# A vision-transformer block with expert-choice routing: the routing's maxima found in rows of a score tile

**Trace summary.** How to read it: one execution, slowest core, us unless ns; L and a number is a source line. 1 busy time by engine, 2 the same in 40 slices (tenths; PEclk the granted TensorE clock), 3 DMA queues, 4 the chain that set the end, 5 groups by cost and what they waited for, 6 DMA issues and landing times. The chain is left out here.

```text
span 2239.1 us, 56659 instructions
## 1 busy us (share of the span) xinstructions
PE 1943.1 (87%) x13675; PEld 1624.3 (73%) x13675; DVE 2046.2 (91%) x10229; ACT 1171.2 (52%) x4012; POOL 1360.2 (61%) x2146
## 2 busy tenths in 40 slices
PE   3577899898989888999888898998989999888888
PEld 2455777777877777787777777777777777777677
DVE  1899999999999999999999999999999999999910
ACT  1344555555555555555555555555555555555532
POOL 3244666666666666666776666667566666766552
PEclk8677987999898889988898999998799898989765
DMA  9544224444332344443234444332444433340000
GB/s 136 73 55 58 39 38 55 62 62 52 53 49 42 53 62 62 55 54 47 42 52 62 62 61 52 46 52 39 62 62 60 53 46 44 47 62 13 5 4 8
DMA packets 152724, 113.92 MB, mean 51 GB/s; under 512 B 13562, under 2 KB 148072, under 8 KB 152392
## 3 DMA queue, kind: packets, MB, share of 16 engines
q1 hardware_dynamic: 152392, 110.30, 36.4%
HBM read 90.98 MB, written 6.49 MB: 44 GB/s over the span
## 5 line engine op out<-in xcount | busy, mean ns | idle before, releaser
L696 DVE MATCH_REPLACE8 left<-top,left 128x198 f32<-128x198 f32 x2400 | 816.0, 347 | 2.6 <-issue 2.5
L686 DVE MAX8 top<-left 128x8 f32<-128x198 f32 x2400 | 740.7, 350 | 2.4 <-issue 1.3
L624 POOL TENSOR_TENSOR prob<-left,ex 128x198 f32<-128x198 f32 x800 | 477.4, 606 | 410.4 <-DVE left L696 320.3
L1311 PE MATMUL pT<-ident,prob 128*99 128x128 f32 x1600 | 371.9, 319 | 91.5 <-POOL prob L624 91.2
L1005 ACT ACTIVATE ex<-pS,nmax 128x198 f32<-128x198 f32 x800 | 296.3, 423 | 202.7 <-DVE left L696 176.2
L1311 PEld LDWEIGHTS pT<-ident,prob 128*99 128x99 f32 x1600 | 245.5, 187 | 187.7 <-POOL prob L624 113.2
L997 ACT ACTIVATE nmax<-top 128x2 f32<-128x2 f32 (+1 forms) x384 | 78.9, 205 | 538.7 <-issue 509.4
L1024 PE MATMUL pA<-tokWT,X 126*99 126x128 f32 (+1 forms) x1280 | 291.4, 365 | 31.0 <-DMA X<-in_x_dram 31.0
L1062 PE MATMUL pS<-KT,QM 128*128 128x198 f32 x1024 | 255.7, 379 | 50.3 <-ACT ex L1005 50.3
L1024 PEld LDWEIGHTS pA<-tokWT,X 126*99 126x99 f32 (+1 forms) x1280 | 269.3, 282 | 31.8 <-DMA X<-in_x_dram 17.6
L686 DVE MAX8 top<-pS 128x8 f32<-128x198 f32 x800 | 249.0, 353 | 39.2 <-issue 38.7
(11 more groups left out here) (170 smaller groups left out, 3375.9 us busy)
## 6 DMA issues: line engine op xcount, KB each, us to landing
X<-in_x_dram SPq DMA_DIRECT2D x192, 150.1 KB
X<-in_x_dram SPq DMA_DIRECT2D x192, 149.3 KB
X<-in_x_dram SPq DMA_DIRECT2D x192, 148.5 KB
HR<-Hs SPq DMA_DIRECT2D x32, 198.0 KB
out_dram<-Y SPq DMA_DIRECT2D x32, 198.0 KB
QM<-QT SPq DMA_DIRECT2D x248, 24.8 KB, 1.9
PT<-in_L_tok_W_dram SPq DMA_DIRECT2D x1, 294.0 KB, 2.9
PT<-in_L_ffn_b_dram SPq DMA_DIRECT2D x6, 8.0 KB
```

Source lines behind the costliest of these rows:

```text
L624: pool.tensor_tensor(prob[:, q.buf, :], left[:, q.buf, :], ex[:, q.buf, :], ALU.mult) \
L686: dve.max(top[:, q.t, at:at + 8], src).then_inc(top_found[r], 1)
L696: dve.match_replace(left[:, q.buf, :], what, src, TAKEN).then_inc(taken[r], 1)
L1311: ins = pe.transpose(pT[m.bank][0:LC, at:at + 128], prob[:, m.buf, LC * c:LC * c + LC], ident[:, :])
```

**Old kernel.**

| | before |
|---|---|
| median of three runs | 2237.28 us |
| the profiled execution's own time | 2240.99 us |
| span of the profile, first to last instruction | 2239.1 us |
| VectorE (DVE) busy | 2046.2 us, 91% |
| TensorE (PE) busy | 1943.1 us, 87% |
| GpSimd (POOL) busy | 1360.2 us, 61% |
| ScalarE (ACT) busy | 1171.2 us, 52% |
| mean granted TensorE clock | 0.87 |

**Task.**

```python
h = concat([cls_tok, tokenised(x)], axis=1)              # 64 x 198 x 128
# attention: topk of the scores, softmax over these alone
attn = einsum('bhle,bhse->bhls', Q, K) / scale           # 64 x 8 x 198 x 198
topv, top_idx = top_k(attn, 26)
attn_w = zeros_like(attn).at[bi, hi, li, top_idx].set(softmax(topv))
h = h + einsum('bhls,bhse->bhle', attn_w, V) @ Wo.T + bo
# experts choose tokens
affinity = softmax(einsum('bsd,de->bse', ln(h), gate_weight), axis=-1).transpose(0, 2, 1)   # 64 x 16 x 198
gating, index = top_k(affinity, 24)
x_e = gelu(x_in @ w1 + b1) @ w2 + b2                     # x_in: the chosen tokens
out = h + scatter_add(gating * x_e, index)
```

**Change tried.** The tail tile has 96 rows that matter (two images, 8 heads, 6 queries). Before, it held 128 rows, 8 queries per head. Now rows 0 to 31 of it are left for the affinities, and the 96 follow. The two images' tail scores accumulate in one bank by two matmuls with 128 columns, zero outside the image's own. TensorE then transposes the affinities over the first 32 rows of that bank. The four rounds of the tile so find the routing's maxima in the same instruction; only FIND_INDEX8 stays of the routing's own, run for 32 rows after the tail tile's MAX8 in each of three rounds. The tail tile moves from place 0 to index 8 of the group, in a unit with tile 7. The copy to `affT` is gone, the indices are cast one unit earlier, and `found` and `take` no longer call `settle`. The last two groups, which have no score tile beside them, are routed by `route_alone`.

```diff
-    TILES = [("tail", 0, 0)]
+    TILES = []
     for i in range(G):
         TILES += [("full", i, h) for h in range(H)]
+        TILES += [("tail", 0, 0)] if i == 0 else []
         TILES += [("half", i, h) for h in range(H // 2)]
+    TAIL = TILES.index(("tail", 0, 0))
+    ROUTE = slice(0, G * NX)
...
+            def find(g, r, src):
+                if r == 0:
+                    dve.wait_ge(routed, g)
+                else:
+                    dve.wait_ge(route_step, 3 * g + r)
+                dve.max_index(idxu[:, 8 * r:8 * r + 8], top[ROUTE, TAIL, 8 * r:8 * r + 8], src) \
+                   .then_inc(route_step, 1)
+            def settle_routes(g):
+                dve.wait_ge(route_step, 3 * g + 3)
+                dve.wait_ge(spread_made, g)
+                dve.wait_ge(routeT_done, g)
+                dve.tensor_copy(chosen[:, :], idxu[:, :]).then_inc(routed, 1)
...
             def found(q, r):
-                settle(dve, q.n + 1 + q.t % 2, q.n + 1, q.n - NB + 1)
                 if r == 0:
                     dve.wait_ge(scored, q.n + 1 + q.t % 2)
                     dve.wait_ge(gathered, past(2 * q.group - (q.t < FIRST)))
+                    if q.t in (TAIL - 1, TAIL) and q.group >= 2:
+                        dve.wait_ge(affT_done, q.group - 1)
+                        dve.wait_ge(routeT_done, q.group - 2)
...
             def take(q, r):
-                settle(dve, q.n + 1, q.n - NB + 1)
                 dve.wait_ge(top_found[r], q.n + 1)
+                if q.t == TAIL and q.group >= 2 and r < 3:
+                    dve.wait_ge(route_step, 3 * (q.group - 2) + r + 1)
...
-                    dve.max_index(idxu[:, 8 * r:8 * r + 8], m, affT[:, r, :]).then_inc(route_step, 1)
-                    if r < 2:
-                        dve.match_replace(affT[:, r + 1, :], m, affT[:, r, :], NEG).then_inc(route_step, 1)
...
-                    dve.max(route[:, 1, 8 * r:8 * r + 8], affT[:, r, :]).then_inc(route_step, 1)
...
+                        if TAIL in ts and tiles and s.runs(3):
+                            q = s.tile(TAIL)
+                            if r < 3:
+                                dve.wait_ge(top_found[r], q.n + 1)
+                                find(s.group(3), r, pS[q.bank][ROUTE, q.cols] if r == 0 else left[ROUTE, q.buf, :])
+                            else:
+                                settle_routes(s.group(3))
+                        elif TAIL in ts and r == 0 and s.runs(3):
+                            route_alone(s)
...
-                    act.activation(affT[:, 0, :], pO[0:G * NX, 0:L], ACT.Copy).then_inc(affT_copied, 1)
...
-                    for i in range(G):
-                        ins = pe.matmul(dst[64 * i:64 * i + 64, 0:L], QMtail[q.gpar][:, i, :], k[:, i, :],
-                                        start=True, stop=True)
-                    ins.then_inc(scored, 1)
+                    pe.matmul(dst[:, 0:L], QMtail[q.gpar][:, 0:128], k[:, 0, :], start=True, stop=False)
+                    pe.matmul(dst[:, 0:L], QMtail[q.gpar][:, 128 - TROWS:256 - TROWS], k[:, 1, :],
+                              start=False, stop=True).then_inc(scored, 1)
+            def affinities(q, g):
+                pe.wait_ge(aff_made, g + 1)
+                for c in range(2):
+                    at = q.cols.start + LC * c
+                    ins = pe.transpose(pS[q.bank][ROUTE, at:at + LC], aff[:, c, :, :].rearrange("p i e -> p (i e)"),
+                                       ident[0:LC, 0:LC])
+                ins.then_inc(affT_done, 1)
...
                         score(q)
                         if t:
                             score(s.tile(t + 1))
+                            if t == TAIL - 1 and s.runs(3):
+                                affinities(s.tile(TAIL), s.group(3))
```

More of the change, by code:

```diff
@@ L60, in vit_block @@
     NT = T * NG
-    TAILR = 64 // H
+    TAILR = L - 192
+    TROWS = H * TAILR
+    ROUTE = slice(0, G * NX)
     EMBED = (0, 0, 5, 5, 3, 3, 3, 3, 2)
@@ L71, in vit_block @@
     assert KEEP == 3 * 8 + 2
-    assert L == 198 and T == 25 and T % NB == 0 and G * H * TAILR == 128
+    assert L == 198 and T == 25 and T % NB == 0 and G * TROWS + G * NX == 128
     with ExitStack() as ctx:
@@ L115, in vit_block @@
         QM = sb2("QM", [D, G, H, L])
-        QMtail = sb2("QMtail", [D, G, H * TAILR])
+        QMtail = sb2("QMtail", [D, G * 128])
         own_head = sb("own_head", [D, H])
@@ L130, in vit_block @@
         rtail = sb("rtail", [128, G, L - 192])
-        rwide = sb("rwide", [128, T - 1, E])
+        rwide = sb("rwide", [128, T, E])
         own_row = sb("own_row", [128, H])
@@ L162, in vit_block @@
         aff = sb("aff", [LC, 2, G, NX])
-        affT = sb("affT", [G * NX, 3, L])
-        route = sb("route", [G * NX, 2, CAP])
+        chosen = sb("chosen", [G * NX, CAP])
         idxu = sb("idxu", [G * NX, CAP], u32)
@@ L268, in vit_block @@
         affT_done = sem("affT_done")
-        affT_copied = sem("affT_copied")
         route_step = sem("route_step")
         routed = sem("routed")
+        alone_step = sem("alone_step")
         routeT_done = sem("routeT_done")
@@ L438, in _ @@
                 pool.memset(VP[p][:, :, :, :], 0.0)
+                pool.memset(QMtail[p][:, :], 0.0)
                 pool.memset(QM[p][:, :, :, :], 0.0).then_inc(zero_ready, 1)
@@ L535, in body @@
                         pool.wait_ge(scored, past((g - 1) * T))
-                        pool.tensor_tensor(QMtail[p][:, :, :].rearrange("p i (h r) -> p i h r", h=H),
+                        pool.tensor_tensor(QMtail[p][:, :].rearrange("p (i c) -> p i c", i=G)[:, :, ROUTE.stop:ROUTE.stop + TROWS]
+                                           .rearrange("p i (h r) -> p i h r", h=H),
                                            QT[:, :, L - TAILR:L].rearrange("p i (a r) -> p i a r", a=1)
@@ L554, in body @@
                         pool.tensor_tensor(rtail[:, :, :], tail_sel[:, :, :],
-                                           rinv[:, 0:1].rearrange("p (a b) -> p a b", b=1)
+                                           rinv[:, TAIL:TAIL + 1].rearrange("p (a b) -> p a b", b=1)
                                            .broadcast_to([128, G, L - 192]), ALU.mult).then_inc(tail_inv_made, 1)
                         pool.tensor_scalar(rwide[:, :, :],
-                                           rinv[:, 1:T].rearrange("p (n a) -> p n a", a=1).broadcast_to([128, T - 1, E]),
+                                           rinv[:, :].rearrange("p (n a) -> p n a", a=1).broadcast_to([128, T, E]),
                                            1.0, None, ALU.mult).then_inc(rwide_made, 1)
@@ L585, in body @@
                         pool.tensor_tensor(spread[:, :, :],
-                                           route[:, 0:1, :].broadcast_to([G * NX, NX, CAP]),
+                                           chosen[:, :].rearrange("p (a k) -> p a k", a=1)
+                                           .broadcast_to([G * NX, NX, CAP]),
                                            own_exp[:, :].rearrange("p (e a) -> p e a", a=1)
@@ L657, in fold_and_split_biases @@
                 dve.wait_ge(ident_ready, 1)
-                dve.tensor_reduce(own_row[:, :], ident[:, :].rearrange("p (i h r) -> p h i r", i=G, h=H),
+                dve.tensor_reduce(own_row[:, :], ident[:, ROUTE.stop:128].rearrange("p (i h r) -> p h i r", i=G, h=H),
                                   axis=AX.XY, op=ALU.add).then_inc(sel_made, 1)
@@ L663, in fold_and_split_biases @@
                 dve.tensor_reduce(tail_sel[:, :, :],
-                                  ident[:, :].rearrange("p (i h r) -> p i r h", i=G, h=H)[:, :, TAILR - (L - 192):TAILR, :],
+                                  ident[:, ROUTE.stop:128].rearrange("p (i h r) -> p i r h", i=G, h=H),
                                   axis=AX.X, op=ALU.add).then_inc(sel_made, 1)
@@ L674, in mask_first_queries, with route_alone @@
                        .then_inc(q_masked, 1)
+            def find(g, r, src):
[10 more added lines that the diff above has]
+                dve.tensor_copy(chosen[:, :], idxu[:, :]).then_inc(routed, 1)
+            def route_alone(s):
+                g, q = s.group(3), s.tile(TAIL)
+                dve.wait_ge(affT_done, g + 1)
+                dve.wait_ge(gathered, 2 * NG - 1)
+                dve.wait_ge(prob_made, NT)
+                dve.wait_ge(routeT_done, g)
+                for r in range(3):
+                    src = pS[q.bank][ROUTE, q.cols] if r == 0 else left[ROUTE, q.buf, :]
+                    if r:
+                        dve.wait_ge(alone_step, 5 * (g + 2 - NG) + 2 * r)
+                    dve.max(top[ROUTE, TAIL, 8 * r:8 * r + 8], src).then_inc(alone_step, 1)
+                    dve.wait_ge(alone_step, 5 * (g + 2 - NG) + 2 * r + 1)
+                    find(g, r, src)
+                    if r < 2:
+                        dve.wait_ge(route_step, 3 * g + r + 1)
```

(37 more changed lines are left out.)

**Predicted.** VectorE was taken as the bound: 1.45 us of removed instructions less 0.57 us of waiting nets 0.88 us a step, 26 us over thirty groups, plus about 1 us for the other two: 2237 - 27 = 2210 us, range 2192 to 2227 us.

**After the run.** New time over old: 0.976, so faster.

The changed kernel takes 2183.32 us (median of four runs, 2180.71 to 2190.1) beside 2237.1 us for the kernel before on the same chips: a ratio of 0.976, 95% interval 0.9733 to 0.9788. It is faster by 54 us, twice the 27 us that were forecast.

A forecast was written before the change was run, and what follows sets the result against it.

The forecast's parts named there:

- the forecast of 0.88 us a step: Steady steps: 1.45 us of instructions removed less 0.57 us of new waiting; thirty groups routed beside score tiles give 26 us.
- Their own length: VectorE's stream, each step: three MAX8 at 0.27 us and two MATCH_REPLACE8 at 0.32 us removed, 1.45 us a step.
- The first step that failed: Middle steps: VectorE is the bound, so instructions taken from its stream shorten the step, priced at 1.45 us.
- The 5 us of slack a step: TensorE in a 64 us stretch: busy 58.78 us against VectorE's 62.63 us; the saving holds as long as this slack does.
- the way to a slower end: Unit of tiles 7 and 8: affinities 2.42 us late would lose 46 us, giving 2283 us; slower by over 0.3%: chance 0.05.
- The second step that failed: VectorE's stream: the prediction's sum has no term for the missing settle calls.
- The third: Routing on VectorE: three FIND_INDEX8 directly behind their MAX8 each cost 0.19 us of waiting, 0.57 us a step.
- The earlier cast of the indices: Off the path: indices ready a unit earlier for GpSimd should neither add nor take much.
- The copy that ScalarE lost and the two that it gained: Off the path: the copy on ScalarE and two more copies of transposed tiles should neither add nor take much.
- The gain of 1 us at the end: Last two groups, routed without score tiles beside them: they gain about 1 us by the missing copy.

**Why the time fell twice as far as predicted.**

**The main cause is the five VectorE instructions** (three MAX8, two MATCH_REPLACE8 of the routing) that a step, one pass over the score tiles of a group, no longer has. Taken out of the kernel before, alone (each expert is then given fixed tokens), they made it 59 us faster (2237.9 to 2178.4 us); put back into the changed kernel on scratch data, they made it 53 us slower (2183.3 to 2236.3 us). The whole change brought 54 us. VectorE set the pace, as the prediction said. But the forecast of 0.88 us a step, 27 us in all, rests on a sum in which three terms were wrong. A step became 1.89 us shorter; of the 1.01 us between, 0.43 came with the missing calls of `settle`, 0.33 from shorter waits for TensorE, and 0.26 from a waiting that was put too high, while the five themselves came out 0.05 us lower.

**Their own length was right.** The prediction took 0.27 us for a MAX8 and 0.32 us for a MATCH_REPLACE8 from the distances between starts, 1.45 us a step. On the chip the step's busy stream changed by 1.40 us when they were taken out and 1.48 us when they were put back.

**The first step that failed: that shortening VectorE's stream saves its length and no more.** The prediction counted the instructions and left VectorE's idle time, over 1 us of a 64 us step, as it was. That time was waiting for TensorE's scores at the start of a unit (two or three score tiles that VectorE works on together), 1.19 us a step on average: 0.71 us ahead of tiles 3 and 4, in 20 of 26 steps, and 0.47 us ahead of tiles 17 and 18, in five steps, of 1.7 to 3.1 us each. The 5 us of slack a step that the prediction gave TensorE were an average, and there was none of it ahead of tiles 3 and 4. With the five instructions taken out alone the waiting fell to 0.59 us, which is 18 of the 59 us; 0.38 of the 0.60 us lie at tiles 17 and 18. In the changed kernel no step waits there, and why is not shown: taking only `settle`'s waits out of the kernel before ended these waits too. The whole waiting fell only to 0.86 us in the changed kernel, because a new wait came, for the affinities ahead of the unit of tiles 7 and 8 (0.29 us a step): that was the way to a slower end that the prediction named, at 2.42 us a step, and it is real but small.

**What goes with the waits ahead of tiles 3 and 4 is TensorE's clock.** Stage tables of two neighbouring steps of the changed kernel, each from the start of the last score matmuls ahead of the step's first unit to the end of the scores of tiles 3 and 4 (length, busy us of PE, PEld, DVE, ACT, POOL, granted clock, DMA share, GB/s):

```profile
998.74:1009.95 11.21, 11.21 (x51) 11.03 (x52) 10.20 (x51) 7.15 (x15) 5.03 (x7) 0.52 0.01 1
1062.71:1071.98 9.27, 9.27 (x51) 9.20 (x52) 9.27 (x47) 5.67 (x12) 3.88 (x5) 0.63 0.00 1
```

and two of the kernel before:

```profile
635.55:642.31 6.76, 6.76 (x51) 6.69 (x52) 6.76 (x34) 3.28 (x8) 3.82 (x5) 1.00 0.00 1
1025.43:1036.33 10.90, 10.90 (x51) 10.72 (x52) 10.20 (x51) 7.15 (x15) 4.48 (x7) 0.53 0.01 2
```

TensorE is busy throughout in all four, with the same 51 matmuls, and VectorE begins the step's first unit 2.6 us after their start each time. At a granted clock of 1.00 (2.4 GHz) they take 6.76 us, and VectorE does not wait; nor does it at 0.63 and 9.27 us. At 0.52 and 0.53 they take 11.21 and 10.90 us, and VectorE idles for 1.01 and 0.70 us. In the first row the granted clock was low (0.50, 1.2 GHz) from 2.80 us before the stretch, in the second it fell 1.49 us into it, after TensorE had waited for 1.89 us in front of the stretch. So the low level over most of that work makes the wait. Of the 26 steps, 20 waited there in the kernel before, and 13, every second one, in the changed kernel; in both kernels the low level took 7.0 us or more between the start of the step's first unit and the end of these scores in each step that waited, and 6.2 us or less in each that did not. Why a step shorter by 1.5 us moves the low stretch elsewhere is not shown: no run held the clock fixed, and the clock's share alone doesn't order the kernels.

**The second step that failed, the largest term of the miss: the missing calls of `settle` were given no price.** They were some 4,800 wait instructions, 149 a step, on a semaphore reached long ago, and no busy time holds them. With them back the changed kernel took 2203.3 us, 20 us more: gaps of 0.1 to 0.3 us, in which VectorE waited for nothing that the profile shows, came back into its stream (0.51 us a step; 0.44 in the kernel before, 0.01 in the changed one). Their price is not a constant. Taken out of the kernel before, alone, they brought 5 us, since VectorE then waited for the scores instead (waits at unit starts up from 1.19 to 1.37 us a step); taken out after the five instructions they brought 21 us.

**The third: the waiting of each FIND_INDEX8 behind its MAX8 was put too high.** The prediction said 0.19 us each, 0.57 us a step, from the last group's routing, where the pair started 0.46 us apart. In the changed kernel it starts 0.37 to 0.40 us apart, about 0.10 us each over the usual 0.27 and 0.31 us a step. The old pair had a wait of `settle` between its members: in the kernel before with only these waits taken out, the same pair of the last group stands 0.39 us apart. This term is 8 us of the miss. The Trainium skill ("VectorE: DVE Perf Modes", "The DRAIN you can't avoid") says of a chain of eight copies on VectorE that a semaphore after each costs nothing extra; here, with FIND_INDEX8 behind MAX8, 0.10 us was paid by each instruction that waited for the one just ahead of it.

**The earlier cast of the indices was off the path, as the prediction said.** The copy that ScalarE lost and the two that it gained were not tested alone. With the cast of the indices put back one unit later the changed kernel took 2181.9 us, the same, though GpSimd waited 124 us for the indices instead of 4. The gain of 1 us at the end, by the missing copy, was not seen in the last group: VectorE waited 3.30 us for its affinities there instead of 1.82 us.

In one sum along the runs: 2237.9 us, less 59 for the five instructions, less 21 for the waits of `settle`, gives 2157 us; the other parts of the change take 26 us of it back, which gives 2183 us. By the traces these 26 us are about 9 us of FIND_INDEX8 waiting for their MAX8, 8 us of waiting for the affinities and 8 us of longer waits ahead of tiles 3 and 4. This last difference is between two kernels that differ in more than one thing, and no run took it apart.

**What to carry to other kernels.**

Price an instruction on the pacing engine by the distance between starts, but then look at that engine's idle time in the same step, whom it waits for, and whether the wait shrinks or grows when the step gets shorter; here it made 1.40 us of instructions worth 2.0 us a step. Count the sequencer's waits too: waits that are always met cost 20 us in one version of this kernel, 21 in a second and 5 in a third, and no busy column shows them. A releaser called "issue" in front of an instruction with several waits can hide a real one; the end of the other engine's work, set against the start, tells.

**What the runs showed of the hardware that was not expected.**

The gaps come at a fixed count of instructions. Over the 26 steps, every distance between two gaps of the kernel before is within one of a multiple of 128, counted in instructions of VectorE with its waits. The gaps at 1008.22, 1023.84, 1040.05, 1055.57, 1071.16 and 1086.72 us follow each other after 128 instructions, 77 or 78 of them counted ones and 50 or 51 waits. With the waits of `settle` back in the changed kernel the distances are multiples of 128, within one, again. The profile page's line on the instruction queue of the kernel before:

```profile
q14 instruction: 221, 1.81, 0.3%
```

Here 221 packets moved 1.81 MB, 8.2 KB each; the changed kernel has 183 such packets. The 38 that are missing fit the 4,772 missing waits at 128 instructions a packet (37). That suggests that the stream now and then ran out of loaded instructions; it was not tested directly. Without the waits VectorE passes 5.5 instructions a us instead of 7.6, and the gaps are gone (0.00 to 0.02 us a step in every kernel without them). The Trainium skill ("Runtime: NRT & Kernel Launch", "Instruction fetch mechanics") speaks of refills in blocks of 256 instructions and calls the cost of crossing from one to the next mostly hidden; the packets and the count between gaps here say 128, and 0.44 to 0.51 us a step that were not hidden.

A semaphore wait more in front of an instruction also slows its start when it does wait: from the end of the score matmul to the MAX8 it is 0.09 us in the kernel before and 0.04 us in the changed one, 0.04 us too in the kernel before with only `settle`'s waits taken out, and 0.09 us in the changed kernel with them back.

The clock of TensorE fell into a pattern of two steps in the changed kernel: steps of 62.3 and 64.0 us take turns through nearly the whole run, the long one being that in which the granted clock falls earlier ahead of the scores of tiles 3 and 4 (the first of the two rows of the changed kernel above).
